# Slot of an edge in a four-layer graph network: one operation per bucket, additions begun on Pool, tables made earlier

### Which function is being tuned?

```python
x, src, dst, edge_attr_4, edge_attr_64, edge_attr_8, edge_type_8, edge_weight = inputs  # 20000 edges, sorted by dst
edge_index = stack([src, dst])
h = relu(layernorm(x)); x = x + L0(h, edge_index, W, b)                        # mean over neighbours, linear
h = relu(layernorm(x)); x = x + L1(h, src, dst, edge_type_8, edge_weight, ...)  # relational convolution, twice
h = relu(layernorm(x)); x = x + L2(h, edge_attr_4, edge_attr_8, edge_index, ...)
h = relu(layernorm(x)); x = x + L3(h, edge_index, edge_attr_64, ...)
```

```python
mine[b, j] = (bucket(edge j) == b)           # 40 masks of 160 edges in each of 125 partitions
rank[b, j] = running sum of mine[b, :j+1]
slot[j]    = sum over b of mine[b, j] * (rank[b, j] + shift[b])
```

### What was edited?

Three things are changed in `place_edges`.

The shift, the mask and the sum were two operations over all 40 buckets and a reduction that read the product with the bucket innermost. Now there are 40 operations of 160 elements, one per bucket, each with its bucket's shift as a scalar for every partition. The product lies with the edge innermost, and the sum over buckets is made by additions of whole rows of buckets: first the second and the third quarter onto the first, on Pool; then the last quarter and the halving of what is left, on DVE.

The table of groups was a chain of four operations and copies at the end of DVE's list. Now DVE makes one comparison of all four bounds as soon as these are known, and Pool adds the four results and makes the copies.

The table of items (`reached`, `bucket_of`), which the TensorE product reads, is made between the shift's operations and not at the end of the list.

```diff
-    pg.bucket_slot = room[0:EP, used:used + rank].rearrange("p (j b) -> p j b", b=BUCKETS)
+    pg.bucket_slot = room[0:EP, used:used + rank].rearrange("p (b j) -> p b j", b=BUCKETS)
...
 (Pool)
+            pool.wait_ge(sem["group_compared"], 1)
+            nc.gpsimd.tensor_tensor(group_past[:, 0:2, :], group_past[:, 0:2, :], group_past[:, 2:4, :],
+                                    ALU.add).then_inc(sem["group_compared"], 1)
+            pool.wait_ge(sem["group_compared"], 2)
+            nc.gpsimd.tensor_tensor(group_blk[:, :], group_past[:, 0, :], group_past[:, 1, :],
+                                    ALU.add).then_inc(sem["group_compared"], 1)
+            pool.wait_ge(sem["group_compared"], 3)
+            nc.gpsimd.tensor_copy(pg.block_of_group[:, :], group_blk[0:1, :])
+            nc.gpsimd.tensor_copy(pg.block_of_tile[:, :].rearrange("p (g k) -> p g k", k=TG),
+                                  group_blk[:, :].rearrange("p (g a) -> p g a", a=1).broadcast_to([P, NG, TG]))
             for n in range(2):
                 pool.wait_ge(sem["weight_part"], n + 1)
                 rest = weight if n == 0 else pg.weight_part[:, 2, :]
                 nc.gpsimd.tensor_tensor(pg.weight_part[:, 2, :], rest[:, :], pg.weight_part[:, n, :],
                                         ALU.subtract).then_inc(sem["weight_left"], 1)
+                if n == 0:
+                    pool.wait_ge(sem["quarter_slots"], 2)
+                    nc.gpsimd.tensor_tensor(pg.bucket_slot[:, 0:QUARTER, :], pg.bucket_slot[:, 0:QUARTER, :],
+                                            pg.bucket_slot[:, QUARTER:2 * QUARTER, :], ALU.add).then_inc(sem["slots_added"], 1)
+                    pool.wait_ge(sem["slots_added"], 1)
+                    pool.wait_ge(sem["quarter_slots"], 3)
+                    nc.gpsimd.tensor_tensor(pg.bucket_slot[:, 0:QUARTER, :], pg.bucket_slot[:, 0:QUARTER, :],
+                                            pg.bucket_slot[:, 2 * QUARTER:3 * QUARTER, :], ALU.add)\
+                        .then_inc(sem["slots_added"], 1)
...
 (DVE, behind last_group)
+            nc.vector.tensor_tensor(group_past[:, :, :], group_no[:, :]...broadcast_to([P, NB - 1, NG]),
+                                    last_group[:, 0:NB - 1]...broadcast_to([P, NB - 1, NG]), ALU.is_ge)\
+                .then_inc(sem["group_compared"], 1)
...
+            nc.vector.tensor_scalar(reached[:, :], item_last[:, :], pg.lane_no[:, 0:1], None, ALU.is_le)
             link(nc.vector.tensor_tensor(offset[:, :], bounds[:, 0, :], item_last[:, :], ALU.subtract))
+            nc.vector.tensor_reduce(bucket_of[:, :], reached[:, :], AX.X, ALU.add).then_inc(sem["tables_made"], 1)
...
-            link(nc.vector.tensor_tensor(rank[:, :, :], rank[:, :, :], over_j(shift[0:EP, :]), ALU.add))
-            link(nc.vector.tensor_tensor(pg.bucket_slot[:, :, :].rearrange("p j b -> p b j"), rank[:, :, :],
-                                         mine[:, :, :], ALU.mult))
-            link(nc.vector.tensor_reduce(slot[:, :], pg.bucket_slot[:, :, :], AX.X, ALU.add))
+            for b in range(BUCKETS):
+                last = nc.vector.scalar_tensor_tensor(out=pg.bucket_slot[:, b, :], in0=rank[:, b, :],
+                                                      scalar=shift[0:EP, b:b + 1], in1=mine[:, b, :],
+                                                      op0=ALU.add, op1=ALU.mult)
+                if b % QUARTER == QUARTER - 1:
+                    last.then_inc(sem["quarter_slots"], 1)
+            dve.wait_ge(sem["quarter_slots"], BUCKETS // QUARTER)
+            dve.wait_ge(sem["slots_added"], 2)
+            link(nc.vector.tensor_tensor(pg.bucket_slot[:, 0:QUARTER, :], pg.bucket_slot[:, 0:QUARTER, :],
+                                         pg.bucket_slot[:, 3 * QUARTER:4 * QUARTER, :], ALU.add))
+            left = QUARTER
+            while left > 2:
+                half = left // 2
+                link(nc.vector.tensor_tensor(pg.bucket_slot[:, 0:half, :], pg.bucket_slot[:, 0:half, :],
+                                             pg.bucket_slot[:, left - half:left, :], ALU.add))
+                left -= half
+            link(nc.vector.tensor_tensor(slot[:, :], pg.bucket_slot[:, 0, :], pg.bucket_slot[:, 1, :], ALU.add))
...
-            link(nc.vector.tensor_scalar(group_blk[:, :], group_no[:, :], last_group[:, 0:1], None, ALU.is_ge))
-            for b in range(1, NB - 1):
-                link(nc.vector.scalar_tensor_tensor(out=group_blk[:, :], in0=group_no[:, :],
-                                                    scalar=last_group[:, b:b + 1], in1=group_blk[:, :],
-                                                    op0=ALU.is_ge, op1=ALU.add))
-            nc.vector.tensor_copy(pg.block_of_group[:, :], group_blk[0:1, :])
-            for k in range(TG):
-                nc.vector.tensor_copy(pg.block_of_tile[:, :].rearrange("p (g k) -> p g k", k=TG)[:, :, k],
-                                      group_blk[:, :])
-
-            link(nc.vector.tensor_scalar(reached[:, :], item_last[:, :], pg.lane_no[:, 0:1], None, ALU.is_le))
-            nc.vector.tensor_reduce(bucket_of[:, :], reached[:, :], AX.X, ALU.add).then_inc(sem["tables_made"], 1)
             dve.wait_ge(sem["tables_turned"], 1)
```

More of the change, by code:

```diff
@@ L177, in place_edges @@
         group_blk = pg.sb("group_blk", [P, NG], ctx=ctx)
+        group_past = pg.sb("group_past", [P, NB - 1, NG], ctx=ctx)
         bounds = pg.sb("bounds", [P, 2, BUCKETS], ctx=ctx)
@@ L188, in place_edges, with over_buckets, over_j @@
                ("dst_in", "ints_in", "record_in", "blanked", "kept", "iota_done", "chain",
-                "rows_counted", "rows_summed", "ints_read", "weight_read", "weight_rounded", "weight_part", "weight_left", "tables_made", "tables_turned")}
+                "rows_counted", "rows_summed", "ints_read", "weight_read", "weight_rounded", "weight_part", "weight_left", "tables_made", "tables_turned",
+                "quarter_slots", "slots_added", "group_compared")}
         block = ctx.enter_context(nc.Block())
         records = pg.inp["edge_floats"].rearrange("(p j) r -> p j r", j=EC)
+        QUARTER = BUCKETS // 4
+        def over_buckets(x, buckets):
+            return x.rearrange("p (a j) -> p a j", a=1).broadcast_to([EP, buckets, EC])
+        def over_j(x):
+            return x.rearrange("p (b a) -> p b a", a=1).broadcast_to([EP, x.shape[1], EC])
         @block.sync
@@ L270, in link @@
                 dve.wait_ge(sem["chain"], done[0])
[L272 to L276, removed]
             dve.wait_ge(sem["dst_in"], 16)
@@ L293, in _ @@
             dve.wait_ge(sem["iota_done"], 1)
-            link(nc.vector.tensor_tensor(mine[:, :, :], over_buckets(bucket[:, :]), over_j(bucket_no[0:EP, :]),
+            link(nc.vector.tensor_tensor(mine[:, :, :], over_buckets(bucket[:, :], BUCKETS), over_j(bucket_no[0:EP, :]),
                                          ALU.is_equal))
@@ L323, in _ @@
                                               initial=0.0, op0=ALU.add, op1=ALU.add))
+            nc.vector.tensor_tensor(group_past[:, :, :],
+                                    group_no[:, :].rearrange("p (a g) -> p a g", a=1).broadcast_to([P, NB - 1, NG]),
+                                    last_group[:, 0:NB - 1].rearrange("p (b a) -> p b a", a=1)
+                                    .broadcast_to([P, NB - 1, NG]), ALU.is_ge).then_inc(sem["group_compared"], 1)
             link(nc.vector.tensor_tensor(block_base[:, :], last_group[:, :], groups[:, :], ALU.subtract))
```

### What did one profiled run look like?

How to read it: one execution, slowest core, us unless ns; L and a number is a source line. 1 busy time by engine, 2 the same in 40 slices (tenths; PEclk the granted TensorE clock), 3 DMA queues, 4 the chain that set the end, 5 groups by cost and what they waited for, 6 DMA issues and landing times. The chain is left out here.

```text
span 2389.6 us, 38995 instructions
## 1 busy us (share of the span) xinstructions
PE 2053.7 (86%) x11384; PEld 1114.3 (47%) x11384; DVE 1833.2 (77%) x3748; ACT 1416.2 (59%) x2220; POOL 1235.9 (52%) x1056
## 2 busy tenths in 40 slices
PE   0685388898989958999999997899999999999965
PEld 0332377755655533444444453455555554555422
DVE  8999899863333346999999983799999999999723
ACT  1799377602112223444444432899999999999822
POOL 0572377615750005333333302688888888888630
PEclk9998699988999978999999998999999999999988
DMA  2410100102233225333333303332222222222000
GB/s 120 153 26 11 54 0 0 42 16 78 58 86 116 82 67 175 108 92 97 97 92 90 90 19 94 106 92 80 74 78 76 70 79 70 78 75 71 17 0 22
DMA packets 81553, 170.20 MB, mean 71 GB/s; under 512 B 17379, under 2 KB 43222, under 8 KB 80450
## 3 DMA queue, kind: packets, MB, share of 16 engines
q0 software_dynamic: 35840, 98.88, 15.1%
q1 hardware_dynamic: 45624, 70.25, 8.8%
HBM read 144.93 MB, written 23.98 MB: 71 GB/s over the span
## 5 line engine op out<-in xcount | busy, mean ns | idle before, releaser
L792 PE MATMUL e_two_ps<-w,e_first 128*128 128x512 bf16 x1408 | 420.9, 381 | 0.1
L532 POOL DMA_INDIRECT sorted_records<-edge_record,slot_row x160 | 210.9, 1318 | 123.8 <-POOLq L692 60.0
L792 PE MATMUL e_two_ps<-w,e_first_low 128*128 128x512 bf16 x704 | 268.1, 381 | 0.0
L1639 POOL TENSOR_TENSOR e_first_low<-e_first 128x1024 bf16<-128x1024 f32 x88 | 250.1, 2842 | 21.9 <-DVE e_first L1830 21.9
L1644 POOL TENSOR_TENSOR e_msg_low<-e_act 128x1024 bf16<-128x1024 f32 x88 | 225.7, 2565 | 56.3 <-DVE e_act L1842 55.5
L1476 ACT ACTIVATE u_msg<-u_t,slot_record 128x128 f32<-128x128 f32 x528 | 172.9, 391 | 97.6 <-DVE u_t L1515 88.2
L2135 POOL DMA_INDIRECT e_got<-src_table,e_idx x176 | 186.5, 1060 | 70.5 <-issue 35.0
L1395 POOL DMA_INDIRECT u_got<-up_table,u_idx x176 | 168.3, 956 | 76.6 <-issue 41.8
L792 PEld LDWEIGHTS e_two_ps<-w,e_first 128*128 128x128 bf16 x1408 | 134.5, 98 | 149.3 <-issue 3.3
L1441 PE MATMUL u_sum_ps<-u_msg,u_hot 128*125 128x512 f32 x352 | 189.7, 621 | 15.0 <-DVE u_msg L1532 13.5
L584 PE MATMUL pairs_ps<-cell_high,src_hot 128*128 128x144 bf16 x1180 | 154.1, 228 | 33.6 <-DVE src_hot L641 22.5
(11 more groups left out here) (343 smaller groups left out, 5249.6 us busy)
## 6 DMA issues: line engine op xcount, KB each, us to landing
conv_w<-in_L_gnn_basis_dram SPq DMA_DIRECT2D x8, 1024.0 KB, 5.6
sorted_records<-pairs SPq DMA_DIRECT2D x5, 1408.0 KB, 10.9
edge_record<-in_edge_floats_dram SPq DMA_DIRECT2D x2, 3125.0 KB
later_w<-in_L_gnn_W_dram SPq DMA_DIRECT2D x6, 1024.0 KB
attr_parts<-h SPq DMA_DIRECT2D x22, 256.0 KB, 2.1
e_attrT<-attr_parts SPq DMA_DIRECT2D x44, 128.0 KB
e_dst_all<-dst_row SPq DMA_DIRECT2D x44, 125.0 KB
pairs<-in_edge_floats_dram SPq DMA_DIRECT2D x1, 3125.0 KB
```

Of the source, the lines that this page charges most:

```text
L532: pg.nc.gpsimd.indirect_dma_start(out=pg.sorted, out_offset=bass.IndirectOffsetOnAxis(ap=pg.slot_row[:, j:j + 1], axis=0), in_=pg.edge_rec ...
L792: last = nc.tensor.matmul(out, lhsT, rhs, start=(n == 0), stop=(n == len(pairs) - 1))
L1639: nc.gpsimd.tensor_tensor(first_low[:, r % 2, 2 * u:2 * u + 2, :], full, upper(full), ALU.subtract).then_inc(low1, 1)
```

### How long did it take before?

| what | value |
|---|---|
| time, median of 3 runs | 2389.09 us |
| profiled execution, its own time | 2391.39 us |
| its span | 2389.6 us |
| 0 to 72 us: DVE busy | 60.11 us |
| 0 to 72 us: ACT busy | 12.65 us |
| 0 to 72 us: POOL busy | 4.73 us |
| 72 to 235 us: ACT busy | 159.99 us of 163.00 |
| 72 to 235 us: DVE busy | 155.60 us of 163.00 |

### Faster or slower?

Change in run time: +0.19%.

The kernel with the change took 2393.01 us (median of 36 runs, 2389.76 to 2401.35) against 2389.87 us (37 runs, 2386.60 to 2393.54). The ratio is 1.0019, with a 95% interval of 1.0013 to 1.0025, which is 3.1 to 6.0 us. The change makes the kernel slower by a little. The ratio on record is not the quotient of the two medians, which is 1.0013 and stands for 3.1 us. In 12 of its 36 runs the changed kernel took 2396.26 us or more, above every run of the kernel before; what lengthens these runs is not shown.

What follows compares the result with a forecast made beforehand. DVE's wait for Pool's additions, held behind the edge records, bounds the stage: 2.8 us off behind the slots, 7.1 added ahead, 4.3 later in sum. With 4.4 us added, 2393.5 us was predicted, range 2389.0 to 2396.5 us.

Steps and rivals of the forecast that it cites:

- DVE's own work gets shorter: In `place_edges`, the 40 operations of 160 elements, about 0.25 to 0.3 us each, would be over near 51 us.
- The additions start when the records have landed: Pool's two additions stand behind the first weight subtraction, which waits for the edge records: start at about 60.6 us.
- Pool's price: Pool's two 1,600-element additions, at 2.1 ns an element and 0.2 us fixed: about 3.6 us each.
- The tail: DVE's work after Pool's additions: its own additions take 4.1 us, to 72.0 us; 2.8 us come off behind the slots.
- It passes through: The stages behind `place_edges` do the same work, so its later end adds 4.4 us to the whole time.
- The way out that was named: Edge records landing 4.5 us earlier, without the 12.60 us strided operation, would give the old time, 2389 us; no chance given.

### Why was the prediction right?

The main cause: the change put two additions behind a subtraction in Pool's list that waits, through ScalarE, for data from memory, and they did not start before it: their inputs were there at about 45.5 us, and they started at 60.13 us. So DVE, which had finished its part at 51.4 us, stood for 15.97 us until 67.41 us. With the two additions moved ahead of that subtraction and nothing else changed, the kernel took 2385.25 us, a ratio of 0.9982 (0.9973 to 0.9991) to the kernel before, where the change has 1.0019 (1.0013 to 1.0025).

Predicted were 2393.5 us, 4.4 us more than before, and a change within 0.2% as a little likelier than a loss above it. Measured were 2393.01 us, a ratio of 1.0019, and a next loop that starts 4.03 us later.

Point by point:

- **DVE's own work gets shorter, and it does not count.** Predicted was an end of the 40 operations near 51 us; it was 51.44, at 0.30 us an operation. They started 0.90 us later than the old ones (39.52 against 38.62 us), because of the early tables; the prediction left this out, and it cost nothing only because DVE waited for Pool anyway. The three old operations took 26.3 us, the 40 new ones 11.92. The gain is real: with all the additions on DVE too, DVE left the stage at 61.52 us, not at 69.85, and the kernel took 2383.11 us.
- **The additions start when the records have landed.** Predicted was about 60.6 us, measured 60.13, mostly since the records landed at 57.49 us in this execution and at 57.87 in that of before.
- **Pool's price.** It was estimated from its 160- and 512-element operations at 3.6 us for each addition, and the trace has 3.55. The Trainium skill, GPSIMD Engine Reference, section "Elementwise — side-by-side cycle accounting", gives about 2.6 cycles an element for an addition of two tensors at 1.2 GHz. An estimate from that page for 1,600 elements is 3.5 us, and the trace agrees.
- **The tail.** Predicted were 4.1 us for DVE's additions and 2.8 us saved behind the slots. Measured were 4.3 us (67.41 to 71.74; the first took 2.06 us beside Pool's second subtraction, and 1.83 us without it) and 2.78 us. In sum the next loop starts 4.03 us later, where 4.3 us had been added up. The 0.38 us by which the records landed earlier is luck of this execution; without it, it would be 4.4 us.
- **It passes through.** The prediction added the loss to the whole time, since the stages behind do the same work. ScalarE was busy for 159.99 of 163 us behind the barrier, which leaves little slack to give the loss back, and its first operation behind the loop came 4.37 us later than before (the two rows below this list). Over all runs the loss is 3.1 to 6.0 us.
- **The way out that was named did not open.** The records might have landed earlier without the old multiplication of 12.60 us, which writes strided rows. They landed at 57.87 and 58.06 us in the two kernels that have it, and at 57.49 to 58.17 us in the five that don't.

Timeline of ScalarE, its first operation behind the loop, in the kernel before and then in the changed one:

```profile
217.67 6.19 ACT L461 ACTIVATE pairs<-ones 128x7200 f32<-128x7200 f32 x1
```

```profile
222.04 6.19 ACT L490 ACTIVATE pairs<-ones 128x7200 f32<-128x7200 f32 x1
```

The two halves of the change pull apart. With the early tables alone the next loop starts 1.78 us earlier, and with the new slots alone 7.26 us later. They add up to 5.5 us and not to 4.0, mostly because the 1.0 us that the early tables cost DVE ahead of the slots vanishes in the wait for Pool when both are there; another 0.4 us is the earlier landing in the profile of the whole change.

### What carries over to other kernels?

Before work is handed to another engine, look not at how idle that engine is, but at what stands ahead of it in its list and when that is released: Pool was idle for 22.93 us and still could not help. Put work with ready inputs ahead of work that waits for a transfer. Ask too whether the helper runs beside the first engine at all. Here Pool took 3.55 us for what DVE does in 1.8 us, and made no headway while DVE ran, so it gave nothing even in the right place: with all additions on DVE the slots were ready at 59.1 us, shared with Pool, its additions ahead of the subtraction, at 63.4 us.

### What did the hardware show beyond that?

Pool and DVE did not share. DVE's 40 operations have two tensor inputs each in the on-chip memory. With the two additions moved ahead of the subtraction, Pool's first one started among them, at 45.85 us; it took 9.24 us and ended 3.41 us after DVE's last one. Held back until all 40 were done, with nothing else changed, it took 3.55 us. Some twenty separate operations of DVE, 5.8 us in all, let it do at most 0.15 us of its work, and DVE's own 11.92 us did not grow. The Trainium skill, SBUF — State Buffer, section "Who interferes with whom", says that a DVE instruction with two inputs in that memory contends with a GpSimd instruction that reads it. It calls the ports that the two share an exclusive lock, and of DVE's 2-port modes it says that the loser is blocked and not slowed. The trace agrees, and it shows the block held across a row of DVE's instructions. In the other direction the losses were short, since Pool's operations were: DVE's addition of 1,600 elements took 2.06 us beside a subtraction on Pool, and 1.83 us without, and two small operations took 0.37 and 0.46 us beside Pool's work on the group table, and 0.17 and 0.18 us in the kernel before.

One execution's time says little at this size. Between the two profiled executions of before and after, the same instructions of later stages drift apart and together. Timeline of DVE around 900 us, kernel before and then the changed one:

```profile
866.25 0.45 DVE L716 BATCH_NORM_AGGREGATE n_mv<-x_stats 125x2 f32<-125x6 f32 x5 [1.54 <-DVEq L709]
909.58 0.28 DVE L1512 TENSOR_SCALAR u_q<-u_got,slot_record 128x128 f32<-128x128 f32 x1 [9.18 <-POOL total L1411]
```

```profile
869.39 0.45 DVE L745 BATCH_NORM_AGGREGATE n_mv<-x_stats 125x2 f32<-125x6 f32 x5 [1.54 <-DVEq L738]
909.04 0.29 DVE L1541 TENSOR_SCALAR u_q<-u_got,slot_record 128x128 f32<-128x128 f32 x1 [9.13 <-POOL total L1440]
```

The changed kernel is 3.14 us behind at the first and 0.54 us ahead at the second, 40 us later, in a stage that the change does not touch. The granted clock of TensorE from 860 to 910 us was 0.58 of full speed before and 0.63 after, so the times at the lower of its two levels (1.2 of 2.4 GHz) fell differently; that this is the reason for the drift is not shown. The kernel with Pool's additions moved ahead of the subtraction had a profiled span of 2390.8 us though its median is 2385.25 us: its next loop began 4.30 us earlier than before, and later stages had lost more than that. For a change of 4 us the start of the next stage is the sharp measure, and the whole time needs many runs.
